# Cross-attention with a mixture of experts on one Trainium2 core: PV in blocks of two key tiles, a ring of ten tiles

## The diff under test

- `NP_` becomes 10. New are `PAIR` = 2 and `NPAIR` = 2: a step `att` is now `(g, pair)` and takes key tiles 2 pair and 2 pair + 1: eight matmuls in one go, with one raise of `s_av` at the end. It waits for the last exponential and for v of its second tile. All waits on `s_av` count pairs. The exponential n now waits for pair (n - 10) // 8.
- The planner's figure for `att` on TensorE is 1.975 us of time taken for a pair, where it was 1.120 for a tile.
- The weights at the start are staged over ten tiles: loads 10 and 11 alone wait.
- `dynamic_dma_scratch_size` is 8192 bytes per partition; before it was left at its default of 16384. The ring's four tiles more take 8192 bytes per partition.
- `LOOK` and nearly all entries of the due-time tables have other values.

```diff
-NP_ = 6
+NP_ = 10
+PAIR = 2
+NPAIR = KT // PAIR
...
-           "att": (1.120, 1.17), "v": (2.78, 2.98), "turn": (0.436, 0.63), "outa": (1.395, 1.60), "osum": (1.650, 1.85),
+           "att": (1.975, 2.03), "v": (2.78, 2.98), "turn": (0.436, 0.63), "outa": (1.395, 1.60), "osum": (1.650, 1.85),
...
-LOOK = 0.0482
+LOOK = 0.0426
...
-K_AT = ((0.29686, 0.40376), (-0.04542, 0.29441), (0.02773, 0.08012), (-0.31589, 0.13175))
-Q_AT = ((0.44226, 0.47919), (0.23484, 0.31819), (0.08741, 0.37171), (0.25863, 0.4367))
-MAX_AT = ((-0.0746, 0.65113), (-0.03252, 0.72888), (-0.08586, 0.78647), (0.28673, 0.73702))
-ROWS_AT, RECIP_AT, RDEN_AT, OSPLIT_AT, ATT_AT = -0.39061, 0.33435, 1.07093, -0.39162, 0.06092
+K_AT = ((0.17737, 0.32917), (-0.06676, 0.27306), (0.03391, 0.12332), (-0.36248, 0.0798))
+Q_AT = ((0.41689, 0.44452), (0.22572, 0.38938), (0.15766, 0.48119), (0.21384, 0.41343))
+MAX_AT = ((-0.09122, 0.64471), (-0.04898, 0.72386), (0.03696, 0.90366), (0.22145, 0.759))
+ROWS_AT, RECIP_AT, RDEN_AT, OSPLIT_AT, ATT_AT = -0.02924, 0.29201, 1.04897, -0.32083, -0.00839
...
-    "v": (-1, 0.20496, 1.61489), "load_c": (-3, -0.37589, 0.1772), "csplit": (-3, -0.77777, -0.28119), "load_x": (-3, 0.70516, 0.81243),
+    "v": (-1, 0.31587, 1.56315), "load_c": (-3, 0.08839, 0.47212), "csplit": (-3, -1.07277, -0.68353), "load_x": (-3, 0.70493, 0.90564),
...
-                      [("pe", "score", g, kt, h), ("pe", "att", *divmod((n - NP_) // HG, KT))], frees=("score", g, kt, h))
-            p.add("pe", ("att", g, kt), g + (kt + 1) / KT + ATT_AT,
+                      [("pe", "score", g, kt, h), ("pe", "att", *divmod((n - NP_) // (PAIR * HG), NPAIR))], frees=("score", g, kt, h))
+        for pair in range(NPAIR):
+            kt = PAIR * pair + PAIR - 1
+            p.add("pe", ("att", g, pair), g + (kt + 1) / KT + ATT_AT,
                   [("act", "score", g, kt, HG - 1), ("dve", "v", b, kt), ("dve", "divide", g - 1)])
...
-                p.add("dve", ("v", b, t), at("v"), [("pe", "v", b, t), ("pe", "att", GB * b - 1, t)], frees=("v", b, t))
+                p.add("dve", ("v", b, t), at("v"), [("pe", "v", b, t), ("pe", "att", GB * b - 1, t // PAIR)], frees=("v", b, t))
...
-                        on.wait_ge(s_av, (n - NP_) // HG + 1)
+                        on.wait_ge(s_av, (n - NP_) // (PAIR * HG) + 1)
...
-                    on.wait_ge(s_av, KT * (g + 1))
+                    on.wait_ge(s_av, NPAIR * (g + 1))
...
-                        on.wait_ge(s_av, KT * (GB * b - 1) + t + 1)
+                        on.wait_ge(s_av, NPAIR * (GB * b - 1) + t // PAIR + 1)
...
-                    g, kt = at
+                    g, pair = at
                     b, c4 = divmod(g, GB)
-                    on.wait_ge(*drained("score", g, kt, HG - 1))
-                    on.wait_ge(*drained("v", b, kt))
-                    if kt == 0:
+                    tiles = range(PAIR * pair, PAIR * pair + PAIR)
+                    on.wait_ge(*drained("score", g, tiles[-1], HG - 1))
+                    on.wait_ge(*drained("v", b, tiles[-1]))
+                    if pair == 0:
                         on.wait_ge(s_nrm, g)
-                    for h in range(HG):
+                    for kt, h in itertools.product(tiles, range(HG)):
                         last = e.matmul(ps_att[h * DH:(h + 1) * DH, :], lhsT=v_sb[:, kt, (c4 * HG + h) * DH:(c4 * HG + h + 1) * DH],
                                         rhs=p_ring[((g * KT + kt) * HG + h) % NP_][:, :], start=(kt == 0), stop=(kt == KT - 1))
                     last.then_inc(s_av, 1)
...
-    nc = bacc.Bacc("TRN2", target_bir_lowering=False, num_devices=1)
+    nc = bacc.Bacc("TRN2", target_bir_lowering=False, num_devices=1, dynamic_dma_scratch_size=8192)
```

## The program it belongs to

```
h   = layernorm(x)
q, k, v = h @ Wq + bq, ctx @ Wk + bk, ctx @ Wv + bv
sim = einsum('bnid,bnjd->bnij', q, k) / sqrt(32), masked
o   = einsum('bnij,bnjd->bnid', softmax(sim), v)
x   = x + o @ Wo + bo
hn  = layernorm(x)
p   = softmax(hn @ Ws + bs)             # 8 experts
for each expert e: the 512 tokens with the highest p[:, e]
    x[token] += (gelu(hn[token] @ W1[e] + b1[e]) @ W2[e] + b2[e]) * p[token, e]
```

## Where the time went without the edit

| | us |
|---|---|
| median of three runs | 1664.97 |
| the profiled execution, its own time | 1665.4 |
| its span, first to last instruction | 1663.6 |
| TensorE busy | 1596.0 |
| VectorE busy | 1120.7 |
| ScalarE busy | 979.1 |
| GpSimd busy | 299.8 |

### Profiler output for the unedited kernel

The page is one execution under the profiler, slowest core; times in us unless marked ns, Lnnn a source line. Parts: engine busy times, 40 slices in busy tenths (PEclk is TensorE's granted clock), DMA queues, the critical chain, the costliest instruction groups (busy, mean ns, idle before and its releaser), DMA issues.

```text
span 1663.6 us, 22350 instructions
## 1 busy us (share of the span) xinstructions
PE 1596.0 (96%) x7826; PEld 1159.4 (70%) x7826; DVE 1120.7 (67%) x1976; ACT 979.1 (59%) x2119; POOL 299.8 (18%) x396
## 2 busy tenths in 40 slices
PE   7899999999999999999986999999999999999997
PEld 5556666666666666666543777888888888888885
DVE  7677877968789697886846588665554555454543
ACT  5788898998989989899873223222232323232331
POOL 6220221302213022130300201002020202020100
PEclk9999999999999999999998999999999999999998
DMA  5643654736446365463521323416252524343330
GB/s 179 171 123 104 192 147 145 197 91 195 139 145 198 90 196 143 140 185 93 182 85 64 128 91 100 147 51 184 76 159 102 158 95 140 102 135 117 100 112 26
DMA packets 131271, 217.27 MB, mean 131 GB/s; under 512 B 17116, under 2 KB 51056, under 8 KB 131160
## 3 DMA queue, kind: packets, MB, share of 16 engines
q1 hardware_dynamic: 114520, 173.23, 33.2%
q0 software_dynamic: 16640, 42.61, 9.8%
HBM read 157.45 MB, written 57.82 MB: 129 GB/s over the span
## 4 chain that ended last, share of the span: by engine, by line
PE 86%; DVE 7%; DMA 2%; ACT 2%; issue 1%; POOL 0%; SPq 0%; ACTq 0%; DVEq 0%; POOLq 0%
PE ps_gen L894 9%; PE ps_gen L895 8%; PE ps_gen L896 8%; PE ps_gen L1933 7%; PE ps_gen L2101 7%; PE ps_gen L2102 7%; PE ps_gen L2103 7%; PE ps_gen L1901 7%; PE ps_att L1944 7%; PE ps_gen L1883 3%; PE ps_gen L1884 3%; PE ps_gen L1885 3%; PE ps_gen L1960 2%; PE ps_gen L1961 2%; PE ps_gen L1962 2%
## 5 line engine op out<-in xcount | busy, mean ns | idle before, releaser
L1490 DVE TENSOR_REDUCE nmax<-ps_gen 128x1 f32<-128x512 f32 x512 | 331.5, 683 | 76.4 <-PE ps_gen L1901 74.9
L1301 ACT ACTIVATE p_ring<-ps_gen,keep_scale 128x512 f32<-128x512 f32 x512 | 342.8, 706 | 45.9 <-PE ps_gen L1933 32.6
L1289 ACT ACTIVATE ps_gen<-ps_gen,nmax 128x512 f32<-128x512 f32 x512 | 344.0, 681 | 32.6 <-DVE nmax L1490 32.4
L1363 ACT ACTIVATE gel<-ps_gen,b_cols 128x512 f32<-128x512 f32 x128 | 88.3, 690 | 446.4 <-PE ps_gen L896 438.3
L1765 DVE TENSOR_TENSOR gel_lo<-gel,gel_hi 128x512 fp32r<-128x512 f32 x126 | 87.2, 692 | 269.0 <-ACT gel_hi L1364 264.6
L1901 PE MATMUL ps_gen<-kst,qst 97*128 97x512 f32 x512 | 192.5, 423 | 9.2 <-issue 5.4
L1933 PE MATMUL ps_gen<-qst,kst 99*128 99x512 f32 x512 | 196.6, 427 | 3.7 <-DMA qst<-by_row 3.2
L894 PE MATMUL ps_gen<-hT_hi,w_hi 128*128 128x512 f32 x504 | 199.2, 395 | 0.0
L2101 PE MATMUL ps_gen<-w_hi,gel_hi 128*128 128x512 f32 x504 | 198.0, 393 | 0.0
L896 PE MATMUL ps_gen<-hT_hi,w_lo 128*128 128x512 f32 x504 | 196.4, 390 | 0.0
L2103 PE MATMUL ps_gen<-w_hi,gel_lo 128*128 128x512 f32 x504 | 196.4, 390 | 0.0
(11 more groups left out here) (233 smaller groups left out, 2692.3 us busy)
## 6 DMA issues: line engine op xcount, KB each, us to landing
w_raw<-in_L_ffn_W SPq DMA_DIRECT2D x128, 512.0 KB, 3.2
kst<-qk_rows SPq DMA_DIRECT2D x93, 256.0 KB, 4.1
qst<-qk_rows SPq DMA_DIRECT2D x93, 256.0 KB, 4.2
x_in<-in_x POOLq DMA_DIRECT2D x60, 256.0 KB, 4.0
out_x<-x_in SPq DMA_DIRECT2D x32, 256.0 KB, 3.4
qk_rows<-kT_hi SPq DMA_DIRECT2D x31, 256.0 KB, 2.4
qk_rows<-kT_lo SPq DMA_DIRECT2D x31, 256.0 KB, 3.7
qk_rows<-qT_hi SPq DMA_DIRECT2D x31, 256.0 KB, 2.0
```

The source lines that it names most:

```text
L1289: e.activation(psum[:, :], psum[:, :], ACT.Exp, bias=nmax[g % 2][:, c], scale=-1.0, accum_out=den[g % 2][:, c]).then_inc(drained_sem("max" ...
L1301: e.activation(p_ring[n % NP_][:, :], ps("score", g, kt, h)[:, :], ACT.Exp, scale=keep_scale[:, b:b + 1]).then_inc(drained_sem("score", g, ...
L1490: e.tensor_reduce(nmax[g % 2][:, h * TB + t:h * TB + t + 1], ps("max", g, h, t)[:, :], AX.X, ALU.min).then_inc(s_min, 1)
```

## Expected

TensorE was taken to bound attention: 16.8 us saved by pairs, 2.9 of it hidden, 0.9 lost at the end, gives -13.0 us on 1665.4; less 0.4 to the median, 1652.0 us. Range 1642 to 1667.

## On the chip

Change in run time: -0.77%.

The kernel after takes **1650.9 us** (median of four runs, 1649.9 to 1652.0) against 1664.8 for the one before beside it (four runs, 1661.6 to 1665.5): ratio 0.9923, interval 0.9908 to 0.9938, 10.3 to 15.3 us less. The forecast was 1652.0. The profiled execution took 1649.9 with a span of 1648.1, 15.5 less than the span before. The total came out as forecast; where it came from did not.

The account below looks back on a forecast made before the run.

Parts of the forecast that it names:

- the price of a pair: PV on TensorE: a pair costs 2.10 us against 2.40 for two blocks, saving 0.30 us, 16.8 us over 56 pairs.
- Nothing streams within the pair: Rival, PV pairs: each tile costs its whole 1.00 us, so the time is 1656.6 us; chance 0.06.
- What of it is hidden.: Attention stage: ScalarE is full in five of 29 pieces, so 17%, 2.9 us, is lost and 13.9 comes through.
- the start, taken at 0: Start of the kernel: earlier weight loads and new due times of q's and k's stacks change nothing; stack bounds 3.1 us.
- The end of attention: Last PV block: a pair makes it one tile longer on a path without cover, +0.9 us.
- the expert half by nothing: Part after attention: predicted not to shorten at all, while the attention stage shortens by 13 us.
- the due times, taken at 0 as well: Rest of the new due times: taken at 0; better order could win at most TensorE's idle 9.3 us.
- ScalarE is the bound: Rival, whole attention stage: TensorE waits for ScalarE by what it saves; 1665.9 us, no change; chance 0.09.
- its sign: Sign that ScalarE bounds attention: TensorE's waits on ScalarE rise by as much as PV's time falls.
- Locked in step: Rival, attention: ScalarE stands until the block's end at every pair, its PV waits some 80 us; 1677 us; chance 0.13.
- Late transfers: Rival, attention: new due times make a stack miss by 1.7 us in each of eight sequences; 1665.6 us; chance 0.05.
- GpSimd waits for the scratch: Rival, expert gathers: with the smaller scratch each of three waits for the one before, 10.4 us lost; 1662.4 us; chance 0.03.

Follow-up runs that it names:

- gap: Kernel after with 4096 bytes of scratch and, between the two tiles of each pair, a zero matmul moving 32 columns: 1681.2 us, ratio 1.0101 to the kernel before.
- s8: Kernel before with the scratch at 8192 bytes and nothing else changed: 1656.6 us, ratio 0.9952.
- a4: Kernel after with the scratch at 4096 bytes: 1654.2 us, ratio 0.9948 to the kernel before.
- due: Kernel before with the new due times and look-ahead alone: 1706.5 us, ratio 1.0255.
- single: Kernel after with one key tile per PV block and the planner's old cost for a tile: 1688.1 us, ratio 1.0140 to the kernel before.
- olddue: Kernel after with the due times and look-ahead of before: 1731.4 us, ratio 1.0388 to the kernel before.
- hyb4: Kernel after with 4096 bytes of scratch and single PV blocks in the last sequence's four groups: 1650.4 us, ratio 0.9927 to the kernel before.
- b_s384: Kernel before, same order, with ScalarE's sums of exponentials over 384 of 512 keys: 1663.9 us, ratio 1.0000.
- p256: Kernel before, same order, with PV of key tiles 1 to 3 over 256 of 512 queries: 1656.8 us, ratio 0.9962.

## Afterwards

### Why the prediction was right in sum and wrong in its terms

**Right: the price of a pair.** "The second key tile adds two passes at 0.45 = 0.90 us" measured 0.854 (1.854 - 1.00); 0.30 saved per pair is 0.33 by the medians of all blocks: 2 x 0.996 - 1.854 = 0.138 inside them, and 0.195 that the second block's steps in and out took over two ordinary ones. The passes behind the first are a little closer than the forecast's 0.45. The gap experiment, which puts one more exit and entry in, costs 0.48 with its own small matmul. On all 64 pairs 0.33 is about 21 us of TensorE's time. The rival *Nothing streams within the pair* fell with it.

**Wrong: "What of it is hidden."** I let 17% be hidden, from the pieces in which ScalarE is full, and read the rest of a full TensorE queue as "time off the stage, as long as ScalarE can follow". Against s8, which has the same scratch, the whole change gives 4.6 us by the spans (1652.7 to 1648.1), and by the medians about 12.8 - 8.0 = 4.8, with an uncertainty of some 4. The even sequences give 2.9 of the 48 x 0.33 = 16 us that their pairs freed, and the undisturbed ones of the profile before give the same, some 0.5 us each. So from one fitted kernel to the other some four fifths were hidden, not one sixth; even the whole 7.2 us between the two profiles would be less than half. The new tables are in this too, and no run takes them out. The runs show what stood in the place of that step: in the order of before, cuts of TensorE alone or ScalarE alone bring 0 to 6 us, both bring 18.5. My reading is that a piece counts as hidden when any engine or round trip that feeds TensorE is about as late as TensorE, and that this is so nearly everywhere in an order fitted to both. Busy shares of 25 us don't show it. It is a matter of the order: in the new one, time put back into the pairs comes through nearly whole (gap).

**Wrong: the start, taken at 0.** Sequence 1 ends 6.6 us earlier (5.4 against s8), and TensorE starts 4.3 us earlier, beyond the bound of 3.1 that I gave for q's stack. The stack goes by the tables: in the chains of all seven kernels with the old ones it lands 6.6 to 8.0 us after its issue, with single blocks and with pairs, and in six of the seven with the new ones 3.7 to 5.4 (the chain of a4 does not pass through it). So the new due times closed a late transfer where a rival had them open one. The other part is the clock, which the forecast has no term for: 0.87 from 50 to 100 us before is a loss of 6.5 us at full speed, 0.97 after is 1.5, so at most 5 us of the 6.6 can come from it. It does not go by the stack alone: with the new tables and single blocks the sequence ends at 156.2 us (due) and 158.9 (single), with that clock at 0.86; with old tables and pairs at 165.3 (olddue), with 0.89; with both (after, a4, hyb4) at 152.6 to 155.2, with 0.97. These are single profiles, and a start with neither, but with shorter sums, ended at 156.7 (b_s384, 0.93).

**Too small: "The end of attention", +0.9.** The longer last block is there (0.93 us). The sequence lost 5.0: PV waits for exponentials 9.6 us there instead of 3.4, I take it because a pair needs those of both tiles and little other work is left to fill in, and the granted clock of the sequence is 0.93 instead of 0.96, some 3 us at full speed. Single blocks there gave 2.0 us and the clock (0.96) back; the rest is open.

**Wrong: no term for the smaller scratch, and "the expert half by nothing".** The sum has the scratch nowhere, and the one rival that has it makes it a loss. This is 5 us of drain for certain, and 8.0 (5.2 to 10.7) in the run of its own. It made up, with the start, for what the pairs failed to bring: that the forecast's sum was met is luck, by errors of opposite sign. Away from the start, the due times, taken at 0 as well, can't be judged as a term: due times and block size are only good as a pair.

**The rivals.** *ScalarE is the bound* was near in its effect and not as a mechanism: a ScalarE with 26 us less work changed nothing by itself, and its sign did not come: in the even sequences TensorE's waits on ScalarE rose by 2 us. TensorE alone is not borne out either, by p256. The rule of the Trainium skill's page "Perfetto Trace Analysis", section "Identifying the Most-Contended Engine", asks for one engine, the one with the highest occupancy, and would have named ScalarE here; b_s384, with its ratio of 1.0000, does not bear that out. *Locked in step*: ScalarE's waits on PV fell to 3.7 us. *Late transfers*: the even sequences after have 102.8 to 103.1 us each, with no such step. *GpSimd waits for the scratch*: the four gathers are issued within 3.9 us in both kernels (921.6 to 925.5 before, 911.9 to 915.8 after); the smaller scratch was a gain.

**What stays open.** Why s8 gained 3 us more than its drain. How much of the start is the stack and how much the clock. What the last sequence lost beyond the 2.0 us. How a kernel with single blocks in the very order of the new one would stand: only gap comes near it. The ring alone (ten tiles, single blocks, the old tables) was not run.

### What to carry to other kernels

A merged block is well priced from the steps into and out of it in the timeline, but whether the saving arrives is a separate question: where two engines are over 90% busy in a written-out order, shorten each of them alone in the same order, then both, before counting on either. Tables of due times belong to the costs they were fitted to; changing one without the other cost 23 to 66 us against the kernel before, more than the 14 that the whole change gained. And look at the last rows of the span: a setting that touches no instruction of the stage moved its end by 5 us.

### What the hardware showed that was not expected

GpSimd's closing drain goes with the size of the scratch for dynamic transfers: 7.54 us in the six kernels that left it at its default, 16384 bytes, 2.60 in the five with 8192, 1.87 in the three with 4096, the same to the nanosecond within each group. The steps are not in proportion: 4.94 us for 8192 bytes, 0.74 for the next 4096. What it does in that time no row tells.
